# A context load and the splitting of W2 placed later in the first gate phase of a cross-attention and feed-forward kernel

**Profile.** The page is one execution under the profiler, slowest core; times in us unless marked ns, Lnnn a source line. Parts: engine busy times, 40 slices in busy tenths (PEclk is TensorE's granted clock), DMA queues, the critical chain, the costliest instruction groups (busy, mean ns, idle before and its releaser), DMA issues.

```text
span 597.3 us, 7107 instructions
## 1 busy us (share of the span) xinstructions
PE 560.9 (94%) x2530; PEld 253.6 (42%) x2530; DVE 350.0 (59%) x815; ACT 210.4 (35%) x389; POOL 117.6 (20%) x105
## 2 busy tenths in 40 slices
PE   2876899989999999999999999999999999999997
PEld 1432344433434444444444444444444444444443
DVE  6987689878788748776663167876751122222101
ACT  1766877897553211332221022332130122222000
POOL 1763513311106015430000034510000000000000
PEclk9898999998999999999999999999999999999999
DMA  8999967999201421210013031000022000000000
GB/s 283 289 205 312 328 141 169 213 236 232 60 1 34 100 89 35 66 41 2 0 20 86 19 99 26 19 18 2 0 50 74 19 0 2 1 0 1 18 19 35
DMA packets 87763, 49.91 MB, mean 84 GB/s; under 512 B 65712, under 2 KB 74160, under 8 KB 87472
## 3 DMA queue, kind: packets, MB, share of 16 engines
q1 hardware_dynamic: 79328, 44.22, 29.0%
q10 hardware_dynamic: 8400, 5.24, 3.3%
HBM read 25.33 MB, written 8.39 MB: 56 GB/s over the span
## 4 chain that ended last, share of the span: by engine, by line
PE 78%; DVE 6%; ACT 5%; DMA 5%; issue 2%; SPq 2%; POOL 0%; ACTq 0%; DVEq 0%
PE ps_d L507 24%; PE ps_g L456 24%; PE ps_u L456 23%; PE ps_g L396 2%; DVE wn L1006 2%; PE ps_x L436 2%; DMA h_lo<-w_mixed_dram 1%; PE ps_d L388 1%; DMA ring<-in_L_ffn_W_dram 1%; DMA w<-in_L_ffn_W_dram 1%; DMA w<-wn 1%; PE ps_u L406 1%; ACT wn L620 1%; DVE x_sb L947 1%; SPq L294 1%
## 5 line engine op out<-in xcount | busy, mean ns | idle before, releaser
L456 PE MATMUL ps_g<-zt,w 128*128 128x512 f16 x768 | 177.9, 382 | 4.4 <-DMA w<-wn 2.8
L456 PE MATMUL ps_u<-zt,w 128*128 128x512 f16 x768 | 176.2, 379 | 0.0
L507 PE MATMUL ps_d<-w2s,h_hi 128*128 128x512 f16 x512 | 152.2, 379 | 3.5 <-issue 1.8
L456 PEld LDWEIGHTS ps_g<-zt,w 128*128 128x128 f16 x768 | 75.4, 98 | 97.3 <-DMA w<-wn 3.8
L456 PEld LDWEIGHTS ps_u<-zt,w 128*128 128x128 f16 x768 | 75.0, 98 | 90.8 <-DVE ps_d L1019 0.8
L507 PE MATMUL ps_d<-w2s,h_lo 128*128 128x512 f16 x256 | 97.0, 379 | 0.0
L1019 DVE SCALAR_TENSOR_TENSOR ps_d<-hid,hid_sc,ps_u 128x512 f32<-128x512 f32 x64 | 48.1, 752 | 73.5 <-PE ps_u L456 60.0
L686 ACT CAST h_hi<-ps_d 128x512 f16<-128x512 f32 x64 | 37.4, 584 | 151.7 <-DVE ps_d L1019 151.7
L679 ACT ACTIVATE hid<-ps_g,silu_sc 128x512 f32<-128x512 f32 x64 | 43.7, 683 | 97.9 <-PE ps_g L456 97.9
L507 PEld LDWEIGHTS ps_d<-w2s,h_hi 128*128 128x128 f16 x512 | 49.5, 98 | 65.2 <-issue 5.3
L786 POOL TENSOR_TENSOR zb<-zb,mb 128x512 f32<-128x512 f32 x28 | 37.4, 1336 | 151.2 <-DVE mb L892 143.6
(11 more groups left out here) (106 smaller groups left out, 393.4 us busy)
## 6 DMA issues: line engine op xcount, KB each, us to landing
ring<-in_L_ffn_W_dram SPq DMA_DIRECT2D x32, 256.0 KB, 3.5
ctx_sb<-in_ctx_dram SPq DMA_DIRECT2D x16, 256.0 KB, 4.1
x_sb<-in_x_dram SPq DMA_DIRECT2D x16, 256.0 KB, 3.8
w<-in_L_ffn_W_dram SPq DMA_DIRECT2D x16, 256.0 KB, 6.8
out_dram<-x_sb SPq DMA_DIRECT2D x16, 256.0 KB, 2.0
w_mixed_dram<-h_hi ACTq DMA_DIRECT2D x2, 1024.0 KB, 5.9
w_mixed_dram<-w2s ACTq DMA_DIRECT2D x2, 1024.0 KB, 11.5
w<-w_mixed_dram SPq DMA_DIRECT2D x2, 1024.0 KB, 8.4
```

The lines of the kernel that those rows point to most:

```text
L456: last = nc.tensor.matmul(bank, w13[:, w, wt, j * P:(j + 1) * P], zt[:, z, :], start=n == 0, stop=n == 3 * KC - 1)
L507: last = nc.tensor.matmul(ps_d[:, i % 2, :], ht[:, at:at + P], cols(w2s_f16, (2 * c + s) * D, D), start=n == 0, stop=n == 3 * HC - 1)
```

**Starting point.**

| | value |
|---|---|
| time, median of 3 runs (lowest to highest) | 601.57 us (599.48 to 601.86) |
| time of the profiled execution | 599.12 us |
| its span in the profile | 597.3 us |
| mean granted TensorE clock | 0.991 |
| PE busy | 560.9 us (94%) |
| DVE busy | 350.0 us (59%) |
| ACT busy | 210.4 us (35%) |
| POOL busy | 117.6 us (20%) |
| DMA moved | 49.91 MB, mean 84 GB/s |
| chain that ended last, by engine | PE 78%; DVE 6%; ACT 5%; DMA 5%; issue 2%; SPq 2% |

**Computes.**

```python
def quantised(a, peak):              # per block: amax -> scale -> float8 -> back to float32
    safe = jnp.maximum(peak, eps)
    return (a * (448.0 / safe)).astype(jnp.float8_e4m3fn).astype(jnp.float32) * (safe / 448.0)

def reference(x, ctx, W1, W2, W3):   # x, ctx: (4, 512, 512); W1, W3: (2048, 512); W2: (512, 2048)
    # activations in blocks of 1x128, ctx in blocks of 128x128
    x = x + jnp.einsum('emk,enk->emn', quantised(layernorm(x)), quantised(ctx))
    z = layernorm(x)
    hidden = silu(z @ W1.T) * (z @ W3.T)
    hidden = fwht(hidden)            # Walsh-Hadamard transform over the 2048 columns
    return x + hidden @ W2.T
```

**Patch.** SyncE issues the third batch's context load (`load_ctx(2)`) behind its loop over the chunks instead of in chunk 8. `weight_scales` runs in VectorE's chunk 14, behind `hidden(0, 14)`, instead of at the end of chunk 13. Low halves 0 to 3 of W2 are made behind `hidden_low(0, 14)`, low half 4 behind `hidden(0, 15)` and 5 to 15 behind `hidden_low(0, 15)`; before, 0 to 3 stood ahead of `hidden(0, 14)`, and 10 to 15 behind the loop. ScalarE's high halves follow the same order, and `normalise_x(1, 3)` comes behind the last of them.

```diff
--- before.py
+++ after.py
@@ -351,10 +351,9 @@
                     refill_w13(j + 2)
                 if j in (3, 4, 6, 7):
                     turn_q(1, (3, 4, 6, 7).index(j))
-                if j == 8:
-                    load_ctx(2)
                 if j in (9, 11, 13):
                     turn_q(1, TI + (j - 9) // 2)
+            load_ctx(2)
             turn_q(1, NQ - 1)
             store(0, 0)
             turn_z(1, 0)
@@ -737,26 +736,20 @@
                     norm_w13(j + 3, junk_norm)
                 if 2 <= j < 2 + NQ:
                     square_w2(j - 2)
-                if j == 14:
-                    high_w2(4)
-                    high_w2(5)
                 if j == 15:
-                    high_w2(8)
-                    high_w2(9)
-                    normalise_x(1, 3)
+                    for c in (4, 5):
+                        high_w2(c)
                 high_h(0, j)
                 if j + 3 < HC:
                     high_w13(j + 3)
                 if j in (7, 9, 11):
                     normalise_x(1, (j - 7) // 2)
-                if j == 13:
+                if j == 14:
                     for c in range(4):
                         high_w2(c)
-                if j == 14:
-                    high_w2(6)
-                    high_w2(7)
-            for c in range(10, HC):
+            for c in range(6, HC):
                 high_w2(c)
+            normalise_x(1, 3)
             for kb in range(KC):
                 scale_side(1, kb)
             for i in range(TI):
@@ -1146,29 +1139,26 @@
                     x_variance()
                 if j == 7:
                     x_offset(1)
-                if j in (14, 15):
-                    low_w2(4 * j - 54)
-                    low_w2(4 * j - 53)
                 hidden(0, j)
                 if j + 3 < HC:
                     scales_w13(j + 3)
                 if j == 12:
                     weight_peaks()
-                if j >= 14:
-                    low_w2(4 * j - 52)
+                if j == 14:
+                    weight_scales()
+                if j == 15:
+                    low_w2(4)
                 hidden_low(0, j)
                 if j + 3 < HC:
                     low_w13(j + 3)
-                if j == 13:
-                    weight_scales()
-                    low_w2(0)
-                if j >= 13:
-                    low_w2(4 * j - 51)
+                if j == 14:
+                    for c in range(4):
+                        low_w2(c)
                 if j in (7, 9, 11):
                     x_max(1, (j - 7) // 2)
                     x_scales((j - 7) // 2, 1)
                     x_unit(1, (j - 7) // 2)
-            for c in range(10, HC):
+            for c in range(5, HC):
                 low_w2(c)
 
             x_max(1, TI - 1)
```

**Forecast.** The prediction took TensorE as almost always the first gate phase's limit, with VectorE or a transfer behind its waits. Terms of 1.3 and 1.8 us summed to 3.1 us, giving 598.4 us, range 596.0 to 600.6.

**After the run.**

| | before | after |
|---|---|---|
| time, median (lowest to highest), 5 runs each | 600.98 us (599.48 to 601.86) | 597.05 us (595.44 to 598.50) |
| time of the profiled execution, its span | 599.12 us, 597.3 us | 596.98 us, 595.2 us |
| mean granted TensorE clock of that execution | 0.991 | 0.991 |

What follows compares the result with a forecast made beforehand.

Steps and rivals of the forecast that it cites:

- 1.3 us for the context load: First gate phase: with the load moved, the last W1/W3 chunk, the peaks and their GpSimd reduction come about 1.3 us earlier.
- 1.8 us for the order of W2: From the reduction on, VectorE's last low half of W2 ends about 1.8 us sooner relative to the reduction.
- The 1.79 us of idle time at the start of the down phase: TensorE's 1.79 us wait there goes, but part returns as waits for low halves 5 to 15.
- the transposes of W1 and W3 land 2.1 us earlier: At chunk 11, moving the context load's transfers off these transposes lets them land about 2.1 us earlier.
- 0.87 us of VectorE's idle time: Ahead of chunk 11's product, VectorE has only 0.87 us of idle time to give.
- 0.5 us of ring loads: In the first gate phase, ring loads that arrive earlier give VectorE perhaps 0.5 us more.
- the dip at chunk 11: TensorE's clock should not dip behind chunk 11's stop once the load is moved, worth 1.9 us.
- The slower side: Down phase waits longer if ScalarE/VectorE pairs slow or the load hits the last transposes: 603.5 us; chance 0.05 of over 0.5% slower.

**Why the prediction was right, and where it was not.**

The forecast was 598.4 us, 3.1 us less than the 601.57 us then known, as the sum of 1.3 us for the context load and 1.8 us for the order of W2. Measured were 3.9 us less (597.05 against 600.98) in the first comparison and 2.5 us less (598.42 against 600.91) in the second; the stretch from the start of the first gate phase to the start of the second shrank by 2.1 to 2.6 us in two profiles. Direction and size hold; one of the two terms of the sum does not. The order alone accounts for 2.0 us, and that the total came so near is in part luck: what was measured beyond that can't be put down to the moved load.

**The main cause.** The kernel is faster because VectorE's row of work behind the all-reduce, which paces TensorE's first down tile, became 2.0 us shorter. From the all-reduce's result on VectorE had 17.43 us of work and waits until W2's last low half, and TensorE's first down tile can't end before it. With the new order it takes 15.43 us. The waits of at least 0.18 us in that row sum to 2.79 us before and 1.29 us after, and the product of hidden chunk 14 (0.66 us) now runs ahead of it, while VectorE waits for the all-reduce; small gaps take 0.16 us back. From the all-reduce's result to the start of the second gate phase the kernel before takes 54.50 us and the changed one 52.47 in both of its profiles; with the new order alone it is 52.46 in both. In the times: with the order alone, and the context load in its old place, the kernel's ratio was 0.995 (0.9928 to 0.9972) where the whole change beside it had 0.9954 (a first, wider timing of the order alone gave 0.9975, 0.9945 to 1.0004); with halves 0 to 3 put ahead of chunk 14 again it was 1.0001 and the row took 17.58 us. So the gain needs this part, chunk 14 ahead of the first four halves. It accounts for 1.4 us of the row by itself, 0.74 us of waiting for the first high half and the 0.66 us of the product; another 0.90 us is the wait for chunk 15's high part, which the order of the later halves removes and which comes back in another form (0.65 us) where halves 0 to 3 stand ahead of chunk 14.

**The order of W2: forecast 1.8 us, measured 2.0 us.** That the last low half paces the down tile was right: after the change TensorE takes two chunks in 1.60 us from chunk 5 on, the pace of the low halves, and with halves 10 to 15 left out it takes them in 1.30 and the second gate phase starts 0.97 us sooner. The 1.79 us of idle time at the start of the down phase did go, but it was not a gain of its own beside that: TensorE meets low half 5 at 165.6 us and goes at VectorE's pace from there.

**The context load: forecast 1.3 us, measured nothing.** With the load moved alone the ratio was 1.0003 (0.998 to 1.0026). The forecast had the transposes of W1 and W3 land 2.1 us earlier. They gained about half of that: the longest took 5.3 to 5.8 us in three profiles with the load in its old place and 4.1 to 4.8 us in five with it moved, and TensorE's stop became 1.14 to 2.15 us instead of 2.01 to 2.69. It also saw that VectorE can't follow TensorE, and took 0.87 us of VectorE's idle time and 0.5 us of ring loads (the transfers that bring rows of W1 and W3) as the gain. The step that failed is that the reduction would thereby come 1.3 us earlier. Counted from the start of the gate phase, it came at 82.72 us before, at 81.98 to 82.66 us in five profiles with the load moved, and at 81.55 and 81.77 us with the load in its old place and the new order.

The stretch in between on which the load acts, from chunk 8's product to chunk 13's, takes 27.85 us in the kernel before, 27.11 to 27.29 us in the five profiles with the load moved, and 27.12 and 27.13 us in the two with it in place. So the 0.87 us was not the load's. It was the clock's dip: TensorE would have ended chunk 11 about 1.7 us earlier without it, at 140.9 us (an estimate from 142.6 less 1.7), before VectorE was free at 141.85, and where the clock held VectorE didn't wait there, load moved or not. VectorE's instructions between chunks 8 and 12 follow one another with little idle time, and where chunk 11's product no longer waits for TensorE (142.40 us, no idle time before it), ScalarE still waits for ring loads (2.5 us in all between 126 and 155 us, 3.2 before). Whether those loads would have come earlier in another order of SyncE's queue was not tried.

**The clock.** The forecast had it that the dip at chunk 11 would go with the context load, and priced it at 1.9 us from 4.45 us against 2.59. The two are not counted alike; from start to start it is 4.28 against 2.59, 1.7 us. The dip went in the profile, but it is also absent in both profiles where the load stayed and only W2's order changed, behind stops of 2.35 and 2.01 us. Whether the load makes the dip rarer is therefore open. And with the load moved alone the stop ahead of the down phase became 3.18 us and the dip came there. Time that TensorE gets back ahead of a point where it has to wait for VectorE, a faster clock included, is mostly no gain: of the stop of 2.69 us and the 1.7 us of slow clock, 0.72 us (27.85 less 27.13) reached VectorE's row.

**The slower side.** Ten low halves instead of six behind chunk 15 cost nothing beyond the pace that was forecast, since ScalarE and VectorE kept their 1.60 us a pair, and the context load was issued at 157.51 us, when the last transposes of W1 and W3 had landed (TensorE began chunk 15 at 156.82).

VectorE's behaviour here rests on its taking instructions in the order of the program: in the kernel before it stood idle for 0.90 us ahead of chunk 15's low part, while low half 9, next in its program, had its high half since 168.3 us. The Trainium skill, "TensorE: Matmul & The Clock Gate", section "Architectural detail: the array is 16× 32×32, not 1× 128×128", says that the queues of ScalarE and VectorE are strictly first in, first out. The trace agrees: low half 9 began only at 170.12 us, behind the instruction that had waited. The same page, section "Back-to-back issue gap", gives about 216 ns as the gap of a 512-column matmul taken alone at the full clock, and about 131 ns for each in a stream with weight loads. The trace agrees with the first figure and not with the second, though this is a stream with weight loads: twelve take 2.59 us, 216 ns each.

**What to carry to other kernels.**

Find the engine whose row of work ends last at the next point where the engines meet, and change that row; TensorE's visible stops ahead of the meeting point can be worth little: of 2.69 us and a clock dip of 1.7 us here, 0.7 us reached VectorE, all of it through the dip, and moving the load that stood at that stop didn't change the time. Where an engine must wait for a long latency (over 5 us for the all-reduce here, or a first high half from the other engine), put work into the wait that is needed anyway and ready by then; instructions placed behind the wait delay all that follow. For two parts of one change, time each part alone on the same chip, and compare stretches between two events that all the profiles share: here they agreed within 0.02 us where the medians scattered by more than the effect.

**What the runs showed of the hardware.**

TensorE's granted clock fell to half (1.2 GHz instead of 2.4) behind stops of 2.69 us (the kernel before, at chunk 11, granted clock 0.50 in 137 to 139 us) and 3.18 us (the context load moved alone, at the down phase, 0.50 in 167 to 169 us). From the first matmul's start to that of the one behind the group, twelve matmuls took 4.28 us instead of 2.59, and 54 took 13.24 us where 54 times 0.216 is 11.66, so each dip cost 1.6 to 1.7 us. It held behind stops of 2.59, 2.35, 2.15, 2.01 and 1.97 us in five other profiles. Before the stop of 2.69 us TensorE had run for 26 us without one; before those of 3.18 and 2.59 us, which came out differently, it had run for about 5.3 us behind a stop of 0.70 and 1.16 us. What decides between 2.59 and 2.69 us is not settled by these runs.

The span tends to follow the mean granted clock from one execution to the next, for the same program: in the first series of experiments the kernel before had spans of 603.3 us at a mean clock of 0.980, of 599.3 (mean of 12) at 0.986 and of 597.2 (mean of 5) at 0.991. At 0.991 the order alone had 595.0 (4 runs), halves 0 to 3 ahead of chunk 14 had 597.3 (3 runs) and the context load alone 598.4 (4 runs), the same ranking as the profiles give. This scatter is as large as the effect.
